# Both expert stages of an audio transformer: slots in pairs, 64-row remainders on both halves of the array, four PSUM banks

## The edit

The remainder of each first product (channels 128 to 191) no longer runs over 128 rows with zeros in half of them. Its weights are loaded as 64 rows, those of even slots at partitions 0 to 63 and those of odd slots at partitions 64 to 127; GpSimd copies the 64 rows of the transposed tokens to the upper partitions (`xU`, in `upper`). Slots go in pairs: four matmuls over the full height, then four of 64 rows, lower and upper half of the array by turns, into four PSUM banks (`UP`). Then come the second products of the two slots before. The transpose of the next batch moves from slot 1 to the first pair. In VectorE's part of the first stage the operations of a slot are no longer interleaved with those of the slot before.

```diff
@@ -162,7 +162,10 @@
         pair = sb("pair", [128, 8 * N])
 
         w = {name: sb("w_" + name, list(ap.shape)) for name, ap in d.items()
-             if name not in ("frames", "btok", "d_1", "d_2", "b_bd", "c_qk")}
+             if name not in ("frames", "btok", "d_1", "d_2", "b_bd", "c_qk", "b_g", "b_u")}
+        for name in ("b_g", "b_u"):
+            w[name] = sb("w_" + name, [128, T0 * 128])
+        w["b_rem"] = sb("w_b_rem", [128, T0 // 2, 2, 128])
 
         h = sb("h", [P, G, C])
 
@@ -191,7 +194,8 @@
         c_ln = sb("c_ln", [128, 1])
 
         phase()
-        w["d_1"] = own([128, 2, 128 * T1], late)
+        w["d_1"] = own([128, 128 * T1], late)
+        w["d_rem"] = own([128, T1 // 4, 256], late)
         w["d_2"] = own([128, T1, C], late)
         phase()
         frames = own([FRAME, B * N])
@@ -209,6 +213,7 @@
         rstd = [sb(f"rstd{i}", [P, G, 1]) for i in range(4)]
         xn = sb("xn", [P, 2, 2, CP])
         xT = sb("xT", [128, 2, 2, N])
+        xU = sb("xU", [128, 2, N])
 
 
         phase()
@@ -330,6 +335,7 @@
         row_set = [sem("row_set0"), sem("row_set1")]
         bc_set = [sem("bc_set0"), sem("bc_set1")]
         up_ps = [sem("up_ps0"), sem("up_ps1")]
+        xu_set = [sem("xu_set0"), sem("xu_set1")]
         glu_set, u_set, gc_set = sem("glu_set"), sem("u_set"), sem("gc_set")
         qz_set, pads_set = sem("qz_set"), sem("pads_set")
         gelu_set = sem("gelu_set")
@@ -355,7 +361,10 @@
         n_loads = {k: 16 * len(v) for k, v in LOADS.items()}
         n_loads["tok"] += 32
         n_loads["c"] += 16
-
+        n_loads["b"] += 64
+        n_loads["d"] += 32
+
+        UP = (1, 2, 3, 7)
         MO = {0: dict(ph=1, E=E0, load="b"), 1: dict(ph=3, E=E1, load="d")}
 
         def mids(s):
@@ -381,6 +390,18 @@
                         for i in (0, 1):
                             sp.dma_start(w["c_qk"][:, :, i, 0:C],
                                          d[name][:, :, i * C:(i + 1) * C]).then_inc(loaded[k], 16)
+                    elif name in ("b_g", "b_u"):
+                        sp.dma_start(w[name][:], d[name][:, 0, :]).then_inc(loaded[k], 16)
+                        rest = d[name][0:64, 1, :].rearrange("q (j o c) -> q j o c", o=2, c=128)
+                        for o in (0, 1):
+                            sp.dma_start(w["b_rem"][64 * o:64 * o + 64, :, int(name == "b_u"), :],
+                                         rest[:, :, o, :]).then_inc(loaded[k], 16)
+                    elif name == "d_1":
+                        sp.dma_start(w[name], d[name][:, 0, :]).then_inc(loaded[k], 16)
+                        rest = d[name][0:64, 1, :].rearrange("q (j o c) -> q j o c", o=2, c=256)
+                        for o in (0, 1):
+                            sp.dma_start(w["d_rem"][64 * o:64 * o + 64, :, :],
+                                         rest[:, :, o, :]).then_inc(loaded[k], 16)
                     else:
                         sp.dma_start(w[name][:], d[name]).then_inc(loaded[k], 16)
 
@@ -446,11 +467,24 @@
                                                cbcs[0][64 * lo:64 * lo + 64, p, lo:E:2, :])
                     ins.then_inc(cmid_set, 1)
 
+            def upper(m, b, p):
+
+                pool.wait_ge(xt_set[MO[m]["ph"]], b + 1)
+                ge(pool, up_ps[m], 12 * (b - 1))
+                ge(pool, bc_set[m], (2 - m) * b)
+                if m == 0:
+                    ge(pool, cmid_set, b)
+                pool.tensor_tensor(carrier[0:1, 3:4], carrier[0:1, 2:3], carrier[0:1, 2:3], ALU.add)
+                pool.tensor_copy(xU[64:128, p, :], xT[0:64, p, 1, :]).then_inc(xu_set[m], 1)
+                pool.wait_ge(xu_set[m], b + 1)
+
             for m in (0, 1):
                 def body(b, p, first, last, m=m):
                     if first:
+                        upper(m, 0, 0)
                         spread(m, 0, 0)
                     if not last:
+                        upper(m, b + 1, 1 - p)
                         spread(m, b + 1, 1 - p)
                 batches(pool, body)
 
@@ -651,17 +685,30 @@
 
             def m_up(m, b, p, s):
 
+                used = 12 * b + s - 2
                 if m == 0:
-                    ge(pe, u_set, 12 * b + s - 2)
-                    ge(pe, glu_set, 12 * b + s - 2)
-                    tiles = [w["b_g"][:, :, 128 * s:128 * s + 128], w["b_u"][:, :, 128 * s:128 * s + 128]]
+                    ge(pe, u_set, used)
+                    ge(pe, glu_set, used)
+                    whole, rest = [w["b_g"], w["b_u"]], w["b_rem"][:].rearrange("q j i c -> q j (i c)")
                 else:
-                    ge(pe, gelu_set, 12 * b + s - 2)
-                    tiles = [w["d_1"][:, :, 128 * t:128 * t + 128] for t in (2 * s, 2 * s + 1)]
-                for i, wt in enumerate(tiles):
-                    ins = two_k(bank[1 + s % 3][:, i * N:(i + 1) * N],
-                                lambda t: wt[:, t, :], lambda t: xT[:, p, t, :])
-                ins.then_inc(up_ps[m], 1)
+                    ge(pe, gelu_set, used)
+                    whole, rest = [w["d_1"], w["d_1"]], w["d_rem"]
+                for slot in (s, s + 1):
+                    for i in (0, 1):
+                        at = 128 * slot if m == 0 else 128 * (2 * slot + i)
+                        pe.matmul(bank[UP[slot % 4]][:, i * N:(i + 1) * N], whole[i][:, at:at + 128], xT[:, p, 0, :],
+                                  start=i == 0, stop=False, skip_group_check=True)
+                if s == 0:
+                    pe.wait_ge(xu_set[m], b + 1)
+                for i in (0, 1):
+                    for o in (0, 1):
+                        rows = slice(64 * o, 64 * o + 64)
+                        x = xT[rows, p, 1, :] if o == 0 else xU[rows, p, :]
+                        ins = pe.matmul(bank[UP[(s + o) % 4]][:, i * N:(i + 1) * N],
+                                        rest[rows, s // 2, 128 * i:128 * i + 128],
+                                        x, start=False, stop=True, skip_group_check=True)
+                        if i == 1:
+                            ins.then_inc(up_ps[m], 1)
 
             def m_down(m, b, p, s):
 
@@ -694,14 +741,15 @@
                         x_transpose(ph, 0, 0)
                         route(m, 0, 0)
                         comb_transpose(m, 0, 0)
-                    for s in range(12):
+                    for s in range(0, 12, 2):
                         m_up(m, b, p, s)
-                        if s >= 2:
-                            m_down(m, b, p, s - 2)
-                        elif not first:
-                            m_down(m, b - 1, 1 - p, 10 + s)
+                        for was in (s - 2, s - 1):
+                            if was >= 0:
+                                m_down(m, b, p, was)
+                            elif not first:
+                                m_down(m, b - 1, 1 - p, 12 + was)
                         if not last:
-                            if s == 1:
+                            if s == 0:
                                 x_transpose(ph, b + 1, 1 - p)
                             if s == 2:
                                 route(m, b + 1, 1 - p)
@@ -985,13 +1033,13 @@
 
                             sc.wait_ge(up_ps[0], 12 * b + s + 1)
                             ge(sc, gc_set, 12 * b + s - 1)
-                            sc.activation(glu[:, s % 2, :], bank[1 + s % 3][:, 0:N], ACT.Gelu_apprx_sigmoid,
+                            sc.activation(glu[:, s % 2, :], bank[UP[s % 4]][:, 0:N], ACT.Gelu_apprx_sigmoid,
                                           bias=w["b_bg"][:, s:s + 1]).then_inc(glu_set, 1)
                         else:
                             sc.wait_ge(up_ps[1], 12 * b + s + 1)
                             ge(sc, hid_set[1], 12 * b + s - 1)
                             sc.activation(gl[:, s % 2, :, :].rearrange("p i n -> p (i n)"),
-                                          bank[1 + s % 3][:, 0:2 * N],
+                                          bank[UP[s % 4]][:, 0:2 * N],
                                           ACT.Gelu_apprx_tanh).then_inc(gelu_set, 1)
                         if m == 1 and s == 9 and not first:
                             store(b - 1, 1 - p)
@@ -1377,36 +1425,28 @@
                 dv.tensor_tensor(comb[:, :, 0:E], em[:, :, 0:E],
                                  rden[:].to_broadcast([P, 2, E]), ALU.mult).then_inc(comb_set[m], 1)
 
-            def m0_slot(new, was):
-
-
-
-                if new:
-                    b, p, s = new
-                    n = 12 * b + s
-                    if s in (0, E0 // 2):
-                        dv.wait_ge(bc_set[0], 2 * b + (1 if s == 0 else 2))
-                    if s == E0:
-                        dv.wait_ge(cmid_set, b + 1)
-                    dv.wait_ge(glu_set, n + 1)
-                    ge(dv, hid_set[0], n - 1)
-                    c = cbcs[0][:, p, s, :] if s < E0 else cmid[:, p, s - E0, :]
```

(45 more changed lines are left out.)

## The program it belongs to

```python
# first mixture: x is a token's normalised row (192), 8 experts of width 192
gu = jnp.einsum('bsh,ehf->bsef', x, Wgu) + bgu
gu = jnp.minimum(gu, LIMIT)
gate, up = gu[..., :I], jnp.maximum(gu[..., I:], -LIMIT)
activated = (up + 1.0) * gate * jax.nn.sigmoid(gate * ALPHA)
down = jnp.einsum('bsei,eih->bseh', activated, Wd) + bd
output = jnp.sum(jnp.take_along_axis(down, topk_idx[..., None], 2) * router_scores[..., None], 2)

# second mixture: 8 experts of width 128 and 8 of width 256
for e in range(NUM_EXPERTS):
    h = jax.nn.gelu(xt @ w1[:, off:off + wd])
    out = out + comb[:, e:e + 1] * (h @ w2[off:off + wd, :])
```

## Baseline

| | |
|---|---|
| median of 3 runs | 2945.01 us (2942.63 to 2947.37) |
| the profiled execution | 2944.47 us, span 2942.7 us |
| busy over the span | PE 82%, PEld 72%, DVE 64%, ACT 52%, POOL 9% |

### One profiled run, no edit

One profiled execution on the slowest core, in us unless ns is written; L12 is line 12 of the kernel. 1 busy time (PEld: TensorE's weight loads), 2 busy tenths in 40 slices (PEclk: granted clock), 3 DMA queues, 4 the chain that ended last, 5 costly groups with the idle time before them and its releaser, 6 DMA issues.

```text
span 2942.7 us, 41790 instructions
## 1 busy us (share of the span) xinstructions
PE 2416.3 (82%) x11650; PEld 2107.6 (72%) x11650; DVE 1884.5 (64%) x6920; ACT 1540.3 (52%) x4746; POOL 253.4 (9%) x385
## 2 busy tenths in 40 slices
PE   7567677676767666765679999999999799999999
PEld 3456566565656565655568888887888699999998
DVE  3379899899989899999846666664444232222222
ACT  1689888887888888888422232221111222222222
POOL 0100000000000000000011111110000011111110
PEclk9856666666666667565589999999999799999999
DMA  3000000000000000000010000000000000000000
GB/s 113 1 1 1 1 1 1 1 1 1 1 1 1 1 1 1 1 1 1 1 76 1 0 0 0 0 1 1 0 0 0 1 4 6 6 6 6 6 6 9
DMA packets 6550, 19.09 MB, mean 6 GB/s; under 512 B 1814, under 2 KB 5372, under 8 KB 5628
## 3 DMA queue, kind: packets, MB, share of 16 engines
q1 hardware_dynamic: 3520, 13.85, 1.3%
q10 hardware_dynamic: 2848, 3.46, 0.4%
HBM read 13.85 MB, written 3.07 MB: 6 GB/s over the span
## 4 chain that ended last, share of the span: by engine, by line
PE 42%; DVE 36%; issue 12%; ACT 6%; POOL 2%; DVEq 1%; DMA 1%; ACTq 0%; SPq 0%; POOLq 0%
PE bank L465 21%; PE bank L682 9%; DVE late L1278 4%; DVE late L1271 4%; DVE late L1281 3%; DVE late L1275 3%; DVE late L1132 3%; DVE late L1293 3%; DVE late L1203 3%; ACT late L896 2%; POOL arena L439 2%; PE bank L745 2%; DVE late L1285 2%; PE bank L777 1%; PE bank L765 1%
## 5 line engine op out<-in xcount | busy, mean ns | idle before, releaser
L896 ACT ACTIVATE late<-arena,late 125x250 bf16<-125x250 f32 x1152 | 562.2, 499 | 1.2 <-DVE late L1189 1.2
L576 PEld LDWEIGHTS bank<-vaug,late 125*125 125x125 f32 x1536 | 289.4, 277 | 231.8 <-ACT late L906 223.0
L576 PE MATMUL bank<-vaug,late 125*125 125x17 f32 x1536 | 290.4, 327 | 162.3 <-ACT late L906 162.0
L1420 DVE TENSOR_TENSOR pair<-pair,arena 128x500 f32<-128x500 f32 x192 | 140.4, 732 | 440.0 <-PE bank L682 343.4
L465 PE MATMUL bank<-xT,late 128*128 128x250 f32 x1536 | 360.1, 377 | 0.0
L542 PE MATMUL bank<-late 128*125 128x251 f32 x768 | 329.1, 577 | 23.4 <-POOL late L417 21.5
L993 ACT ACTIVATE pair<-bank 128x500 f32<-128x500 f32 x192 | 112.7, 587 | 382.5 <-PE bank L465 382.3
L562 PE MATMUL bank<-w_ident,late 125*125 125x125 f32 x768 | 197.2, 402 | 131.7 <-DVE late L1293 131.2
L465 PEld LDWEIGHTS bank<-xT,late 128*128 128x128 f32 x1536 | 286.2, 191 | 26.0
L682 PE MATMUL bank<-late,pair 128*125 128x192 f32 x1536 | 280.9, 326 | 0.0
L682 PEld LDWEIGHTS bank<-late,pair 128*125 128x125 f32 x1536 | 258.8, 187 | 9.4 <-DVE pair L1420 0.2
(11 more groups left out here) (169 smaller groups left out, 4185.7 us busy)
## 6 DMA issues: line engine op xcount, KB each, us to landing
late<-in_d SPq DMA_DIRECT2D x1, 3072.0 KB, 10.3
out_h<-osb ACTq DMA_DIRECT2D x16, 187.5 KB
late<-in_d SPq DMA_DIRECT2D x1, 2304.0 KB, 15.3
arena<-in_frames SPq DMA_DIRECT2D x1, 1562.5 KB
w_b_g<-in_b_g SPq DMA_DIRECT2D x1, 1536.0 KB
w_b_u<-in_b_u SPq DMA_DIRECT2D x1, 1536.0 KB
w_b_d<-in_b_d SPq DMA_DIRECT2D x1, 1152.0 KB
w_a_qk<-in_a_qk SPq DMA_DIRECT2D x1, 768.0 KB
```

Source lines behind the costliest of these rows:

```text
L576: ins = pe.matmul(bank[5][0:P, at:at + VW], pT[:, s % 2, kh, half * P:half * P + P], vaug[:, p, kh, UH * g + s, :], start=kh == 0, stop=kh ...
L896: ins = sc.activation(mk[:, n_par(u), t, :] if k == 3 else junk[:, t, :], s_sb[:, ub, t, 0:N], ACT.Sign, bias=thr[:, (n_par(u) + k + 1) % ...
L1420: dv.tensor_tensor(hid[:, s % 2, :, :], gl[:, s % 2, :, :], c, ALU.mult).then_inc(hid_set[1], 1)
```

## Forecast, written ahead of the run

The prediction took TensorE to bound both expert stages: 2945 us, less 100 us for the pairs, plus 28 us given back in the first stage, about 2873 us, with a range of 2805 to 2935 us.

## On the chip

Change in run time: -2.9%.

The changed kernel takes 2860.68 us (median of 4 runs, 2859.65 to 2861.89) against 2946.19 us before in the same comparison: a ratio of 0.971, 95% interval 0.9693 to 0.9727. It is 85.5 us faster.

What follows compares the result with a forecast made beforehand.

Steps and rivals of the forecast that it cites:

- TensorE sets the pace in both stages: Both expert stages: TensorE is busy 96 to 98% at a granted clock of 1.00, so it sets the pace.
- The halves overlap: First products of two slots: the last eight passes cost less than 1.67 us, at best five pass times, 1.04 us.
- Weight loads bound the eight passes at 0.92 us: 64-row passes of a pair: weight loads take 0.115 us each, so eight passes cost at least 0.92 us.
- 0.5 us saved per pair: Both expert stages: eight passes take 1.15 us with changes of shape; 96 pairs a stage save 50 us, 100 us together.
- 25 to 30 us given back in the first stage at slot 3: First stage: slot 3's activation stands behind the exponential and two table loads; 1.5 to 2 us a batch over 16 batches.
- VectorE's sequence as a cost (one more wait on itself): First stage: VectorE's three operations of a slot, now in sequence, counted within the 1.5 to 2 us a batch given back.

## Looking back

### Why the prediction was right, and which of its steps missed

It said 2873 us, and 2805 to 2935 us; the kernel took 2860.68 us, from 2946.19 us. The main cause: the 64-row passes of two slots, one on the lower and one on the upper half of TensorE's array, run at the same time. With both on the same half and nothing else changed the kernel took 3009.42 us, 149 us more; with the remainders over the full height in the same pairs, banks and order it took 2966.00 us, 105 us more. In the second stage, where hardly anything waits, the overlap alone can be read: 0.45 us a pair, 2.67 us a batch. Without it the rest of the change, taken together, costs 19 us (2966.00 against 2947.2 us before in that comparison).

- **TensorE sets the pace in both stages: right.** Four passes fewer per pair moved the end almost one for one in the second stage: six pairs of 0.45 us are 2.7 us, and a batch is 3.12 us shorter (38.16 to 35.03 us). The rest there is that the transpose of the next batch no longer waits for VectorE (7 us in all before, apart from the first batch).
- **The halves overlap: right, but by another way.** The prediction had only neighbouring passes overlap, five pass times or 1.04 us for the eight passes, and took 1.15 us with the changes of shape. The eight passes start in four couples 0.01 us apart, four pass times of 0.21 us. Taking turns isn't what does it: in the order lower, lower, upper, upper the same couples stand, and a batch of the second stage takes 35.04 us. The Trainium skill says in "TensorE: Matmul & The Clock Gate", Part 3, that matmuls on different row groups run concurrently; the trace agrees, with two halves and with both passes of a float32 matmul.
- **Weight loads bound the eight passes at 0.92 us: wrong.** The 0.115 us each came from loads over the full height. The loads of the two halves start together too (0.01 us apart): all eight start within 0.54 us, where seven steps of 0.115 us would take 0.81 us.
- **0.5 us saved per pair: nearly right, by luck, from two misses that cancel.** The forecast had 0.63 us of passes go and 0.11 us come back for the changes of shape. Measured, 0.84 us of passes went and 0.39 us came back in gaps where the height changes, 0.45 us net (5.98 to 5.53 us), 86 us over 192 pairs where 100 us was said. That the gaps belong to the change of height was tested: with one more change there and back a pair took 5.92 us. "TensorEngine Tiling (Array Packing)" of the Trainium skill, under Key Properties, says that changing the tiling mode drains TensorE; the trace agrees, at 0.39 us for one change and return among matmuls of 0.21 us a pass.
- **25 to 30 us given back in the first stage at slot 3: the mechanism exists, the size was off, and the larger wait was another.** TensorE waits 0.60 us at slot 3 behind the table loads, not 1.5 to 2 us. It waits 1.10 us a batch at the transpose of the next batch, which moved ahead into the first pair while VectorE normalises those rows only after slot 0. With the normalising put ahead of slot 0 this wait vanished, a batch went from 29.76 to 28.51 us and the kernel to 2839.80 us. These two waits are 1.7 us a batch, but a wait of about 0.5 us that stood at slot 7 before, behind a product of VectorE beside GpSimd's broadcast, is gone; the prediction didn't count it. In all the first stage gave back 0.7 us of its 2.7 us a batch (31.79 to 29.76 us), some 11 us over 16 batches and not 28 us. By the waits alone it would have been 1.1 us; the other 0.4 us wasn't traced. TensorE never waits for GpSimd's extra copy, and in the second stage it waits 0.3 us in all for hidden values, so the slack was there as said.
- **VectorE's sequence as a cost (one more wait on itself): wrong in sign.** What that wait costs by itself wasn't measured, but the new order is what lets pairs work. With the old, interleaved order the changed kernel took 2963.35 us, 103 us more, because a pair's second slot then waits for the next pair's activation to be read. TensorE then waits 82 us in all for those products (10 us in the changed kernel), and the granted clock of the stage was 0.96 instead of 1.00.

The sum by what was measured: 2946 - 86 for the pairs + 11 in the first stage - 7 for the transposes of the second - 5 ahead of the stages + 1 in the performer attention gives 2860 us, beside the measured 2861 us. The prediction lay 12 us above: it had 14 us too much gained by the pairs, 17 us too much given back in the first stage, and nothing for the last three terms, 11 us. The 5 us are not explained; that border moves by some us from kernel to kernel.

### What to carry to other kernels

A contraction over 192 rows is better cut into 128 and 64 than padded to 256, if two of the 64-row parts can be put on different halves of the array (here also into different banks; the same bank wasn't tried). Group them: a change of height and back cost 0.39 us, nearly half of the 0.84 us that the overlap of four such matmuls gave. When one engine's order goes from singles to pairs, check what its partner makes last: the producer must finish a pair before it touches the next, and moved steps (here the transpose) must still stand behind what feeds them, or part of the gain goes into waits (21 us here) or more than all of it (103 us, of a gain of 85.5 us).

### What the runs showed of the hardware that was not expected

- Two float32 matmuls on the lower half, followed in program order by two on the upper half, ran in couples 0.01 to 0.02 us apart, pass beside pass, as they do by turns (one run).
- The weight loads of the two halves ran at the same time as well: eight loads started within 0.54 us, where full-height loads with hardly any matmul behind them came every 0.115 us (24 in 2.76 us).
- At a change between 128 and 64 rows the first weight load started with its matmul (both at 2505.00 us) and not ahead of it, as among matmuls of one height (load at 2503.06, matmul at 2503.22 us).
- A pass over 64 rows takes as long as one over 128: eight on the same half took 1.89 us to the next matmul, against 1.69 us for eight full ones, and the difference lies in two gaps of 0.1 us where the height changes.
- VectorE's operations took longer where they ran beside GpSimd's copy of 64 x 1000 values: normalising two groups took 1.36 instead of 0.66 us, a product 0.97 instead of 0.42 us.
- TensorE's clock fell to 1.2 GHz for stretches of a stage that had held 2.4 GHz, once TensorE waited at almost every pair (82 us in 92 waits); the granted clock was 0.96 over the stage and 0.50 between 1699 and 1702 us.
